# Moving side work between slots in a token-selecting attention and expert kernel

### What is the reference?

```python
# x: 32 clips of 375 rows, 192 wide; KEEP = 262 rows of each are kept
xn = (x - mu) * rsqrt(var + eps) * gamma + beta
idx = top_k(xn @ w + b, 262)                      # token selection
h = take_along_axis(x, idx)
a = layernorm(h)
q, k, v = split_heads(a @ w_qkv + b_qkv)          # 12 heads of 16
s = einsum('bhnd,bhmd->bhnm', q * SCALE, k)
s = einsum('bhnm,hg->bgnm', s, w_l) + b_l         # heads mixed before the softmax
p = softmax(s)
p = einsum('bhnm,hg->bgnm', p, w_w) + b_w         # and after it
h = h + (p @ v).reshape(...) @ w_proj + b_proj
f = layernorm(h)
top2 = top_k(f @ router_w.T, 2)                   # 2 of 8 experts for each row
out = h + sum over the two of softmax weight * (silu(f @ Wg.T) * (f @ Wu.T)) @ Wd.T
```

### What was edited?

The lag between scores and mixing goes from three slots to four, with one more buffer for probabilities and for mixing weights. The ring of scaled query groups has three buffers in place of two. The slot numbers of side work are shifted, ScalarE's and VectorE's slots for one query group are stated apart, and the two counts of the row selection are separate items. Normalizing the selected rows (`hn_make`) moves from GpSimd to VectorE, at slot 19. GpSimd's list for a clip is put in another order: the last query group moves to the beginning of the following clip's list, and the row ids of a clip go out a clip later in three pairs. In the start the memsets, the selection of the first clip, the bias rows and the router's constants are put in another order.

```diff
-P_RING = 5
-Z_RING = 4
+P_RING = 6
+Z_RING = 5
-LAG_T = 3
+LAG_T = 4
+Q_RING = 3
-        q_full = alloc(att, "q_full", [128, 2, 2, GW])
+        q_full = alloc(att, "q_full", [128, Q_RING, 2, GW])
...
-        PROJ, N2T, ROUTE, POS = 8, 16, 18, 23
-        HN, HNT, QQ, KK, VV = 0, 1, 3, 5, 10
-        AV = (19, 4)
-        VALUES_OUT = (23, 7)
-        STATS, MEANS, DOTS, WIDE, TURN, RANK = 3, 4, 5, 10, 11, (14, 15, 18)
-        FIRST_HALVES = {1: 1, 2: 5, 3: 8}
+        PROJ, N2T, ROUTE, POS = 9, 18, 20, 24
+        HN, HNT, QQ, KK, VV = 19, 1, 3, 5, 11
+        AV = (19, 5)
+        VALUES_OUT = (23, 8)
+        STATS, MEANS, DOTS, WIDE, TURN, RANK = 1, 2, 3, 11, 13, (14, 15, 16, 17, 18, 18)
...
-        HALF_SLOTS = {(0, 0): 11, (0, 1): 12, (1, 0): 15, (1, 1): 16, (2, 0): 25, (2, 1): 26, (3, 0): RT, (3, 1): RT + 7}
+        HALF_SLOTS = {(0, 0): (7, 9), (0, 1): (9, 12), (1, 0): (19, 20), (1, 1): (20, 21),
+                      (2, 0): (RT + 3, RT + 5), (2, 1): (RT + 3, RT + 7), (3, 0): (RT + 5, RT + 9), (3, 1): (RT + 5, RT + 9)}
+        FIRST_HALVES = {1: (1, 2), 2: (5, 6), 3: (6, 7)}
...
# GpSimd, start
-            for s in range(AHEAD):
-                sel_score(s)
-            scatter(0)
+            sel_score(0)
             ch.link(pool.memset(qs[:], 0.0))
             ch.link(pool.memset(zsum[:], 1.0))
             ch.link(pool.memset(rz[:], 1.0))
...
+            scatter(0)
+            pool.sem_inc(prep_ready, 1)
+            for s in range(1, AHEAD):
+                sel_score(s)
             scatter(1)
...
+            def route_consts():
...
# GpSimd, a clip
             def q_scaled(b, g):
                 k = b * NG + g
-                wait(pool, qh_lo, 2 * (k - 1))
+                wait(pool, qh_lo, 2 * (k - Q_RING + 1))
...
             def body(b, odd, prev, this, nxt, nxt2):
+                sent = b >= 2
+                if prev and this:
+                    q_scaled(b, 3)
+                if sent:
+                    send_ids(b - 2, 0, 2)
                 if nxt:
                     pool.wait_ge(qs_ready, b + 2)
                     q_scaled(b + 1, 0)
-                    k_again(b + 1, 1 - odd)
                 if b + AHEAD < B:
                     sel_score(b + AHEAD)
                 if nxt:
+                    k_again(b + 1, 1 - odd)
                     q_scaled(b + 1, 1)
+                if sent:
+                    send_ids(b - 2, 2, 2)
+                if nxt:
+                    q_scaled(b + 1, 2)
                 if prev:
                     normalize(b - 1)
-                if nxt:
-                    q_scaled(b + 1, 2)
+                if b + AHEAD < B:
+                    scatter(b + AHEAD)
+                if sent:
+                    send_ids(b - 2, 4, 2)
                 if this:
                     residual(b)
-                if nxt:
-                    q_scaled(b + 1, 3)
-                if nxt2:
-                    hn_make(b + 2)
-                if b + AHEAD < B:
-                    scatter(b + AHEAD)
...
-                    send_ids(b - 1)
...
# ScalarE, start
+            (the copy of the bias rows into qh, bl_hi)
             hnT_out(0)
             q_out(0)
             k_out(0, 0)
-            (the copy of the bias rows into qh, bl_hi)
...
# VectorE
+            def hn_make(b):
+                wait(dve, hnT_psum, b)
+                dve.wait_ge(x_in_loaded, 32 * b + 32)
+                for t in range(3):
+                    n = SIZES[t]
+                    for to, of in ((slice(0, C), slice(0, C)), (slice(C, DUP), slice(CA, C))):
+                        ins = dve.tensor_scalar(hn[0:n, t, to], x_in[0:n, t, of], x_in[0:n, t, C:C + 1], x_in[0:n, t, C + 1:C + 2],
+                                                ALU.subtract, ALU.mult)
+                ins.then_inc(hn_ready, 1)
...
+                    if b + 2 < B and r == HN:
+                        hn_make(b + 2)
...
# VectorE, start
-            (memsets of qh and kT, ones in prob and kT, before all else)
-            for s in range(AHEAD):
-                row_stats(s)
-                row_means(s)
-                row_dots(s)
+            first_rows(0)
+            (memsets of qh and kT)
             dve.wait_ge(consts_ready, 1)
             choose(0)
+            (ones in prob and kT)
+            for s in range(1, AHEAD):
+                first_rows(s)
...
+            choose(1)
             (split of the weights, w_lo_ready)
-            for s in range(1, AHEAD):
-                choose(s)
-            dve.wait_ge(prep_ready, 2)
-            hnT_lo(0)
-            k_lo(0, 0)
-            v_out(0, 0)
+            hn_make(0)
+            choose(2)
             (split of the bias rows, bl_ready)
+            hnT_lo(0)
+            hn_make(1)
+            k_lo(0, 0)
+            v_out(0, 0)
```

More of the change, by code:

```diff
@@ L406, in turned_bank, with halves @@
             return bank[TURNED[(b * RT + r) % 2]]
-        HALF_SLOTS = {(0, 0): 11, (0, 1): 12, (1, 0): 15, (1, 1): 16, (2, 0): 25, (2, 1): 26, (3, 0): RT, (3, 1): RT + 7}
[L410 to L416, removed]
+        HALF_SLOTS = {(0, 0): (7, 9), (0, 1): (9, 12), (1, 0): (19, 20), (1, 1): (20, 21),
+                      (2, 0): (RT + 3, RT + 5), (2, 1): (RT + 3, RT + 7), (3, 0): (RT + 5, RT + 9), (3, 1): (RT + 5, RT + 9)}
+        FIRST_HALVES = {1: (1, 2), 2: (5, 6), 3: (6, 7)}
+        assert all(HALF_SLOTS[g, j][0] >= min(RT, GT * (g + 1)) for g in range(NG) for j in range(2))
+        def halves(b, r, step, nxt, this, prev):
+            own = [(b, g, j) for (g, j), at in HALF_SLOTS.items() if at[step] == r + RT and this and prev]
+            own += [(b, g, j) for g, at in FIRST_HALVES.items() for j in range(2) if at[step] == r and this and not prev]
+            return own + [(b + 1, g, j) for (g, j), at in HALF_SLOTS.items() if at[step] == r and nxt]
         def value_steps(b, r, prev, this):
@@ L439, in _ @@
             sp.dma_start(tokp[:], tok).then_inc(tok_loaded, 16)
+            sp.wait_ge(x_loaded[0], 16)
             load_rows(1)
@@ L593, in _ @@
[L593 to L605, removed]
+            def route_consts():
+                ch.link(pool.memset(hres[:], 0.0))
+                ch.link(pool.memset(n2[:], 0.0))
+                ch.link(pool.memset(lg[:], 0.0))
+                ch.link(pool.memset(ones[:], 1.0))
+                ch.link(pool.affine_select(out=upper[:], in_=ones[0:TILE, 0:TILE], compare_op=ALU.is_gt, fill=0.0,
+                                           base=0, pattern=[[1, TILE]], channel_multiplier=-1))
+                ch.link(pool.iota(iota8[:], pattern=[[0, 3], [1, E]], base=0, channel_multiplier=0,
+                                  allow_small_or_imprecise_dtypes=True))
+                ch.link(pool.memset(valid[:], 1.0))
+                ch.link(pool.affine_select(out=valid[:], in_=valid[:], compare_op=ALU.is_gt, fill=0.0, base=KEEP,
+                                           pattern=[[-TILE, 3], [0, E]], channel_multiplier=-1))
+                ch.link(pool.iota(run[:], pattern=[[REGION, E]], base=0, channel_multiplier=0,
+                                  allow_small_or_imprecise_dtypes=True))
+                ch.link(pool.iota(idc[:], pattern=[[TILE, 3]], base=0, channel_multiplier=1,
+                                  allow_small_or_imprecise_dtypes=True))
@@ L627, in later_consts @@
                 pool.sem_inc(consts_ready, 1)
[L629 to L639, removed]
             def q_scaled(b, g):
                 k = b * NG + g
-                wait(pool, qh_lo, 2 * (k - 1))
+                wait(pool, qh_lo, 2 * (k - Q_RING + 1))
                 n = tiles_of(g)
                 for j in range(2):
-                    pool.tensor_tensor(q_full[:, g % 2, j, 0:n * ROWS].rearrange("p (r h q) -> p r h q", r=n, h=H),
+                    pool.tensor_tensor(q_full[:, k % Q_RING, j, 0:n * ROWS].rearrange("p (r h q) -> p r h q", r=n, h=H),
                                        qs[:, j, GT * QT * g:GT * QT * g + QT * n].rearrange("p (r q) -> p r q", r=n).unsqueeze(2).to_broadcast([128, n, H, QT]),
@@ L687, in normalize, with send_ids @@
                 c.end()
-            def send_ids(b):
+            def send_ids(b, first, count):
                 wait_apart(pool, slots_ready, b + 1, pool_passed)
-                for t in range(3):
+                for i in range(first, first + count):
+                    t, k = i // 2, i % 2
                     n = SIZES[t]
-                    for k in range(2):
-                        pool.indirect_dma_start(out=who, out_offset=bass.IndirectOffsetOnAxis(ap=slot_u[0:n, k, t:t + 1], axis=0),
-                                                in_=who_out[0:n, k, t, :], in_offset=None).then_inc(ids_sent, 16)
+                    pool.indirect_dma_start(out=who, out_offset=bass.IndirectOffsetOnAxis(ap=slot_u[0:n, k, t:t + 1], axis=0),
+                                            in_=who_out[0:n, k, t, :], in_offset=None).then_inc(ids_sent, 16)
```

(61 more changed lines are left out.)

9 lines of the change are left out of this document (removed).

### What does the profiler show before the change?

The page is one execution under the profiler, slowest core; times in us unless marked ns, Lnnn a source line. Parts: engine busy times, 40 slices in busy tenths (PEclk is TensorE's granted clock), DMA queues, the critical chain, the costliest instruction groups (busy, mean ns, idle before and its releaser), DMA issues.

```text
span 2728.8 us, 70483 instructions
## 1 busy us (share of the span) xinstructions
PE 2510.2 (92%) x21633; PEld 2275.8 (83%) x21634; DVE 1566.6 (57%) x5115; ACT 1658.2 (61%) x4906; POOL 1697.2 (62%) x2063
## 2 busy tenths in 40 slices
PE   1799999999999999999999999919999999999998
PEld 1688888888888888888888889818888888888887
DVE  4576777777677777777777775552333333333332
ACT  1677777777787777877777777743333333333333
POOL 5667777777777777777777775434444444444444
PEclk9899999999999999999999999969999999999999
DMA  2111111111111111111111110082222222222222
GB/s 62 34 27 26 30 28 30 32 25 35 26 30 28 31 29 27 34 27 31 27 32 28 24 26 15 19 263 35 38 36 36 36 37 37 35 36 37 37 37 29
DMA packets 124203, 101.73 MB, mean 37 GB/s; under 512 B 48309, under 2 KB 113013, under 8 KB 123826
## 3 DMA queue, kind: packets, MB, share of 16 engines
q0 software_dynamic: 41856, 41.42, 9.2%
q1 hardware_dynamic: 82098, 57.12, 8.6%
HBM read 59.15 MB, written 39.05 MB: 36 GB/s over the span
## 4 chain that ended last, share of the span: by engine, by line
PE 66%; ACT 12%; DVE 9%; issue 6%; POOL 5%; DMA 2%; ACTq 0%; POOLq 0%; SPq 0%; DVEq 0%
PE bank L1146 18%; PE bank L1001 11%; PE bank L1012 10%; PE bank L1162 10%; PE bank L1026 5%; ACT prob L829 4%; PE bank L1036 3%; PE bank L1155 3%; PE bank L979 3%; ACT qh L824 2%; ACT wz L835 2%; DVE parts L1236 2%; POOL n L684 2%; ACT pT L843 2%; DVE qh L1273 2%
## 5 line engine op out<-in xcount | busy, mean ns | idle before, releaser
L1001 PE MATMUL bank<-kT,qh 128*120 128x262 f32 x4320 | 738.5, 301 | 8.0 <-DVE qh L1273 8.0
L1012 PE MATMUL bank<-wz,prob 121*88 121x120 f32 x5184 | 686.4, 268 | 38.4 <-ACT wz L835 33.4
L1012 PEld LDWEIGHTS bank<-wz,prob 121*88 121x88 f32 x5184 | 589.1, 158 | 72.6 <-ACT wz L835 71.4
L1001 PEld LDWEIGHTS bank<-kT,qh 128*120 128x120 f32 x4320 | 573.6, 185 | 42.8 <-issue 42.6
L843 ACT ACTIVATE pT<-bank 88x360 f32<-88x360 f32 (+1 forms) x864 | 400.6, 464 | 322.8 <-PE bank L1012 321.0
L1297 DVE TENSOR_REDUCE nmax<-bank 120x1 f32<-120x262 f32 x864 | 367.3, 425 | 329.0 <-PE bank L1001 320.6
L923 ACT ACTIVATE sg<-bank 128x256 f32<-128x256 f32 x414 | 158.6, 383 | 522.6 <-PE bank L1146 522.6
L1146 PE MATMUL bank<-wgu,x_hi 128*128 x1242 | 465.1, 429 | 1.4 <-DVE x_lo L1519 1.4
L647 POOL TENSOR_TENSOR q_full<-qs,late 128x840 f32<-128x840 f32 (+1 forms) x256 | 401.3, 1589 | 74.6 <-DVE qh L1273 45.6
L829 ACT ACTIVATE prob<-bank,nmax 120x262 f32<-120x262 f32 x864 | 406.4, 470 | 44.4 <-DVE nmax L1297 43.1
L756 POOL DMA_INDIRECT out<-yo,to_row x138 | 220.9, 1601 | 332.6 <-DVE yo L1532 295.3
(11 more groups left out here) (171 smaller groups left out, 3492.4 us busy)
## 6 DMA issues: line engine op xcount, KB each, us to landing
xr<-x SPq DMA_DIRECT2D x32, 281.2 KB
wgu<-WgT SPq DMA_DIRECT2D x8, 768.0 KB, 12.3
wgu<-WuT SPq DMA_DIRECT2D x8, 768.0 KB, 14.5
wd<-WdT SPq DMA_DIRECT2D x1, 4608.0 KB, 29.0
x_in<-xs SPq DMA_DIRECT2D x32, 133.4 KB
x_res<-xs SPq DMA_DIRECT2D x32, 132.0 KB
out<-hres SPq DMA_DIRECT2D x32, 132.0 KB
n_rows<-n SPq DMA_DIRECT2D x32, 132.0 KB
```

The source lines that it names most:

```text
L1001: ins = pe.matmul(score_bank(r)[0:ROWS, 0:KEEP], qh[:, q, ROWS * r:ROWS * r + ROWS], kT[:, (4 * odd + k) * KEEP:(4 * odd + k + 1) * KEEP], ...
L1012: ins = pe.matmul(turned_bank(b, r)[0:TILE, H * n * t:H * n * (t + 1)].rearrange("p (h q) -> p h q", h=H), prob[0:ROWS + 1, (b * RT + r) % ...
```

### How fast was the old version?

| what | before |
|---|---|
| three runs, us | 2728.43 (2723.98 to 2733.52) |
| profiled execution, us | 2730.56, its span 2728.8 |
| TensorE busy (matmul), us | 2510.2 (92%) |
| VectorE, ScalarE, GpSimd busy, us | 1566.6, 1658.2, 1697.2 |
| 900 to 955 us, one clip of the attention stage: TensorE, VectorE, ScalarE, GpSimd busy, us of 55 | 52.30, 40.62, 42.14, 41.16 |
| 0 to 62 us: TensorE busy, us | 8.79 (2.95 + 5.84) |
| 1780 to 1840 us, between attention and experts: TensorE busy, us of 60; DMA share | 7.49; 0.91 |
| 1920 to 2700 us, experts: TensorE busy, us of 780 | 780.00 |

### Did it help?

Run time went up by 2.1%.

The changed kernel took 2786.53 us (median of four runs, 2780.34 to 2791.47) against 2728.99 us of the kernel before: a ratio of 1.021 with a 95% interval of 1.0183 to 1.0238, so slower by 2.1%. The profiled execution took 2780.34 us, its span 2778.6 us. TensorE is busy 2520.6 us (91%), its mean granted clock over the execution 0.958 in place of 0.980.

The account below looks back on a forecast made before the run. TensorE was taken to bound the attention part, about 53 us a clip in steady state. 2728 us less 50 us (attention waits) and 20 us (start), plus 1 us (end), gave 2659 us, range 2625 to 2702.

Parts of the forecast that it names:

- attention waits: Attention part: TensorE's listed idle time in steady state was to shrink, together about 50 us won.
- the start: Before the first scores: earlier row statistics, normalization on VectorE and bias rows off the chain were to win 20 us.
- a single stall of 10.9 us: GpSimd's one stall in the attention part: half of it, 5 us, was counted as gain.
- missed deadlines of both engines: Each clip: VectorE and GpSimd late, 3 us more per clip, outweighing the start, about 2755 us; chance of slower 0.06.
- the lag of four: Mixing matmul's 33.4 us wait for scaled mixing weights: needed a slot later, some 28 us were expected back.
- The router's wait of 17.4 us: Attention part: to go nearly whole, because a head-value step now stands between the transpose and the router.
- The wait for the split of the normalized rows: Attention part: this wait of 19.9 us was mostly to stay, the distance being still two slots.
- The row statistics: Start: waiting until 14.42 us behind memsets, they were to begin some 9 us sooner.
- The bias split: Start: the bias rows, two writes of 2.90 us and 3.69 us, together 9.5 us, were to leave the chain.
- One slot of lag: End: one more slot of lag was to cost about 1 us.

### Why was the prediction wrong?

The forecast was 2659 us, as a sum of 50 us from attention waits and 20 us from the start, less 1 us; the kernel took 2787 us. The attention stage, forecast 50 us shorter, became 54 us longer.

**The main cause.** In nearly every clip TensorE now waits 3.6 us for the rows that GpSimd normalizes ahead of the router, 96.5 us in 27 pieces, and 25.9 us more, in 29 short pieces, for the hot rows of the routing (they mark each row's two experts, and VectorE computes them); and behind the long waits its granted clock falls to the lower level. In the attention stage the clock loss grows from 22.1 to 80.3 us and the idle time from 89.0 to 132.7 us. Together that is 102 us, against 48 us less of all other TensorE time: 54 us longer. The wait comes of GpSimd's list being late: in a clip looked at, from the arrival of the queries to the normalized rows it takes 28.0 us where TensorE allows about 24.5 us.

Two parts of the change make it late together. A query group and a pair of ids, 7 us, now stand ahead of the normalization in GpSimd's list. And VectorE's remainders of the scaled queries (the second part of their split) moved to the slots in which GpSimd makes the next query groups. The two engines hold each other up there: the full groups take 2016 ns an instruction in place of 1640 ns, and with two smaller steps GpSimd's list is 3.8 us a clip longer. Either part taken back removes the wait. With the split slots of the last two groups put back alone, the groups took 1637 ns and the wait was gone; with the remainders cut short, 1653 ns, and it was gone. With the query group alone moved behind the normalization it was gone as well, though the groups still took 1957 ns, and so it was with group and ids moved (2008 ns).

**Why none of these remedies gave the forecast time.** Each time TensorE, let go at one point, was caught at another. The remainders cut short, in a kernel that leaves most of them out, came nearest: 2730 us in a single run, 5 us above the kernel before as measured beside it, with 81 us of waiting for the hot rows. With the query group alone moved the kernel took 2745 us in a single run, 20 us above the kernel before, with 56 us of waiting at the transpose of the next clip's rows. With group and ids moved, a VectorE instruction of 222 ns met a query group and took 3.17 us, TensorE waited for it in 28 clips, and the kernel took 2842 us; there the idle time was 12 us lower and the clock loss 84 us higher than in the changed kernel. With the split slots put back the kernel took 2793 us with the same idle time and the same clock loss as the changed kernel, spread over five other waits. So the 3.6 us wait, with the low clock behind it, is where this kernel lost its time, but it is only the first of several late results of side work. What the kernel would take with all of them in time was not shown.

**The step that failed.** Adding up the waits that end was right for most of them: the listed idle time without the two new waits fell from about 92 to 11 us, and other TensorE time fell by 48 us besides. The prediction stopped there. It put what GpSimd's new order and VectorE's new slots cost at nothing, without a reason, and counted only 5 us of gain, half of a single stall of 10.9 us behind the last clip; that stall is still there, as 12.7 us. In place of nothing, the new waits cost 122 us (96.5 and 25.9) and the low clock 58 us. The prediction did name missed deadlines of both engines as the strongest way to the other side, with 3 us a clip and 2755 us, and gave it a chance of 0.06. That case came, with 3.6 us of waiting and about 1.8 us of low clock a clip (58 us over 32 clips); the low clock, and VectorE and GpSimd holding each other up, were not in it. The order of GpSimd's list could have been laid beside the slots of TensorE: 3.2 us for a query group and about 4 us for a pair of ids had been put ahead of the normalization, whose slot moved by two slots only.

**The lag.** The forecast put 28 us on the lag of four. The wait for the mixing weights did go, from 33.4 us to none listed; but with the lag put back to three in the kernel that took 2842 us, it was 7.0 us and the time was the same (2837 us). So the lag was not shown to be what took it away; what it is worth in a kernel without long waits, in which ScalarE catches up, stays open. The wait was larger than its row: besides the 33.4 us of matmuls, TensorE's weight loads waited 71.4 us for the same weights before, and 0.6 us after; how much of the 48 us of other TensorE time that explains is open. The forecast's 1.3 us of ScalarE's work a slot is a sum of mean times that overlap; on the chain of the kernel before, copy, exponential and scaling follow each other in 1.09 us (0.36, 0.45, 0.28), against 1.23 us from score to score in a short slot of that kernel.

**The router and the split rows.** The router's wait of 17.4 us went as forecast (0.8 us); whether the head-value step now ahead of it did that was not tested. The wait for the split of the normalized rows was to stay and went too, from 19.9 to 2.0 us; with the old split slots it came back with 41.5 us, so it hangs on what stands around it in the engines' lists as well, and not on its distance of two slots alone.

**The start.** Forecast 20 us, measured 10.9 us. The row statistics, forecast some 9 us sooner, begin at 9.87 us in place of 14.42 us, 4.6 us sooner. The bias split was taken off the sum with 9.5 us, but VectorE's part of it, 3.53 us, only moved, and is still on the chain; VectorE's counts for the second and third clip stand there now too. **The end.** One slot of lag was counted with 1 us; the way to the first expert matmul became 5.4 us longer, and the cause of that stays open.

### What carries over to other kernels?

When side work moves between engines or slots, lay the new list of each engine beside the deadlines of the engine that sets the end, result by result; the sum of waits that end says nothing of waits that begin. Look for pairs of VectorE and GpSimd instructions that the new slots put side by side, since a short one (222 ns here) can be held for the whole of two long ones in a row (3.2 us). And don't weigh waits by their total alone: in the attention stage before the change 174 listed waits of 92 us in all left the granted clock at 0.987, while with the remainders cut short 38 waits of 88 us left it at 0.953. Nor is the length of a single one all: with the split slots put back 155 waits of 136 us, 0.9 us on the mean, left it at 0.953 too.

### What did the runs show of the hardware?

In these traces a VectorE instruction that reads two tiles and a GpSimd instruction that falls beside it hold each other up. `place` (two tiles), on three columns, took 222 ns alone and 3.15 to 3.20 us beside the two instructions of a query group, which lasted 3.21 us together; the other way round a query group of GpSimd took 4.72 us in place of 3.23 us beside VectorE's remainders, and its three-column step 1.07 us in place of 0.20 us. `place` began 0.07 us after the first of the two instructions and ended only with the second, so it was not let in between them. The Trainium skill, page "SBUF — State Buffer", section "Who interferes with whom", says that a VectorE instruction with two SBUF inputs contends with a GpSimd instruction that reads SBUF, that their shared ports are an exclusive lock, and that the order of issue decides which one blocks. This case's traces agree on the blocking, with the numbers above; on the order they agree for the first instruction, but the second of the group came after `place` and still went ahead of it.

One input alone doesn't always keep VectorE out of it: `hn`, 192 columns from one tile with per-partition numbers, took 360 to 365 ns on the mean in four of these kernels, 444 ns in the changed one, 652 ns in another and 1337 ns in the one where it fell beside a query group, while `place`, rewritten for one tile and one column at a time, took 268 ns there, 275 ns at most, beside a query group too. The same section of the Trainium skill says that `tensor_scalar` can enter a mode that also takes the shared ports; the `hn` rows agree.

Behind a wait of 2.4 to 3.6 us in the middle of full work, TensorE's granted clock was at its lower level for several microseconds. In the kernel with the normalization moved up it was 0.50 for 5.8 us behind a wait of 2.42 us, and the score matmuls of one slot took 1.43 us there and 0.85 us before the wait. Several short waits close together did the same: with the split slots put back, four waits of 0.47 to 1.53 us between 894 and 901 us were followed by a clock of 0.72 and 0.71 in the two stretches of 3 us from 900 us, while a wait of 1.03 us by itself, at 888 us, left it at 1.00. That cost is not in any list of waits; it has to be read from the granted clock of the stretch behind it.
